# Fewer expert weight tiles converted ahead, and later; the scatter table zeroed at the end of attention

### What does this kernel compute?

```python
mod = (silu(c) @ wmod).reshape(B, 6, 1, 2048)
sa, ca, ga, sb, cb, gb = mod[:, 0..5]            # ga, gb: magnitude at least 0.25
h = layernorm(x) * (1 + ca) + sa
x = x + ga * attention(h, wq, wk, wv, wo)        # softmax over all 4096 keys
h = layernorm(x) * (1 + cb) + sb
# ffn(h):
top_v, top_i = top_k(h @ router_w + router_b, 2); w = softmax(top_v)
out = sum over the two experts e of w_e * silu(h @ expert_w[e] + expert_b[e])
y = h + out @ proj_w + proj_b
x = x + gb * norm_w * y / rms(y)
```

### What does the change do?

The number of converted tiles goes from 43 (every third) to 26 (every fifth). The conversions are no longer issued as K and V tiles are evicted, but behind the scatters of the first six token tiles in the output projection, four or five after each. The eight writes of zeros into `xs`, 4 MB each, are no longer spread over the loads of `wmf`; four follow the K/V load that is issued when group 4 is done, four the one after.

```diff
-NCV = 43
+NCV = 26
@@ SyncE's queue, for k in range(96)
-                if k % 8 == 7 and k < 64:
-                    if k == 7:
-                        sp.wait_ge(s_con, 1)
-                    sp.dma_start(out=bass.AP(xs, k // 8 * T * D, [[D, 128], [128 * D, 8], [1, D]]),
-                                 in_=zero[:, :].unsqueeze(1).to_broadcast([128, 8, D])).then_inc(s_z, 16)
                 if k % 12 == 5 and k // 12 + 1 < NG:
...
+                    if gg >= 5:
+
+                        sp.wait_ge(s_con, 1)
+                        for e in range(4 * (gg - 5), 4 * (gg - 4)):
+                            sp.dma_start(out=bass.AP(xs, e * T * D, [[D, 128], [128 * D, 8], [1, D]]),
+                                         in_=zero[:, :].unsqueeze(1).to_broadcast([128, 8, D])).then_inc(s_z, 16)
@@ GpSimd's queue
             def convert(c):
                 g.dma_start(out=bass.AP(wbs, c * 128 * DC * EC, [[DC * EC, 128], [1, DC * EC]]),
-                            in_=bass.AP(expert_w, 3 * c * 128 * DC * EC,
+                            in_=bass.AP(expert_w, 5 * c * 128 * DC * EC,
                                         [[DC * EC, 128], [1, DC * EC]])).then_inc(s_cv, 16)
-            for c in range(NCV):
-                g.wait_ge(s_kvev, 1 + 112 * c // NCV)
-                convert(c)
@@ load_weights
-                            in_=bass.AP(wbs if w % 3 == 0 else expert_w,
-                                        (w // 3 if w % 3 == 0 else w) * 128 * DC * EC,
+                            in_=bass.AP(wbs if w % 5 == 0 else expert_w,
+                                        (w // 5 if w % 5 == 0 else w) * 128 * DC * EC,
@@ the scatters, for tc in range(8), after the two of tile tc
+                for c in range(NCV * tc // 6, NCV * (tc + 1) // 6) if tc < 6 else ():
+                    convert(c)
```

### What did one profiled run look like?

One profiled execution on the slowest core, in us unless ns is written; L12 is line 12 of the kernel. 1 busy time (PEld: TensorE's weight loads), 2 busy tenths in 40 slices (PEclk: granted clock), 3 DMA queues, 4 the chain that ended last, 5 costly groups with the idle time before them and its releaser, 6 DMA issues.

```text
span 2272.5 us, 47077 instructions; the slowest of 8 cores (2220.8 to 2272.5 us)
## 1 busy us (share of the span) xinstructions
PE 1861.3 (82%) x17557; PEld 1200.4 (53%) x17557; DVE 922.9 (41%) x1708; ACT 949.5 (42%) x1554; POOL 198.3 (9%) x391
## 2 busy tenths in 40 slices
PE   0223999999998989899999899935789999991886
PEld 0121444444444656666666564414578888880433
DVE  0533044434302455455432215776633333330455
ACT  0110122222212989788798892427512222220222
POOL 1120000000001000000000000122111111110110
PEclk9999999999999999999999999966899999995899
DMA  8899766757544889889751862679497888978354
GB/s 145 179 195 189 134 140 140 157 116 162 117 108 143 272 247 293 241 260 300 221 177 39 92 133 99 198 205 254 108 180 166 189 188 196 196 139 218 116 188 157
DMA packets 144382, 397.56 MB, mean 175 GB/s; under 512 B 39520, under 2 KB 79712, under 8 KB 122848
## 3 DMA queue, kind: packets, MB, share of 16 engines
q0 software_dynamic: 42080, 164.68, 37.7%
q1 hardware_dynamic: 83264, 204.43, 29.6%
q10 hardware_dynamic: 18816, 25.43, 3.2%
HBM read 419.94 MB, written 114.57 MB: 235 GB/s over the span
## 4 chain that ended last, share of the span: by engine, by line
PE 65%; DMA 21%; DVE 6%; issue 3%; ACT 3%; SPq 1%; DVEq 0%; POOL 0%; ACTq 0%; POOLq 0%
PE ps L768 13%; PE ps L822 10%; PE p L695 8%; PE ps L685 8%; PE ps L814 8%; DMA eo<-eos 5%; PE p L660 4%; PE ps L914 4%; DMA wmf<-wmod 3%; PE p L965 3%; DMA xin<-xb 3%; DMA ks<-kst 2%; DMA wk<-wk_t 2%; PE ps L771 2%; DMA wm_bf<-wmod 2%
## 5 line engine op out<-in xcount | busy, mean ns | idle before, releaser
L1441 ACT ACTIVATE pt<-ps,bias_g 128x1024 bf16<-128x1024 f32 x512 | 555.2, 1114 | 85.1 <-PE ps L685 83.4
L695 PEld LDWEIGHTS p<-vg,pt 128*128 128x128 bf16 x4096 | 274.8, 98 | 157.2 <-issue 52.1
L695 PE MATMUL p<-vg,pt 128*128 128x129 bf16 x4096 | 321.0, 221 | 33.1 <-DVE avs L1051 32.6
L685 PE MATMUL ps<-qu,kg 128*128 128x512 bf16 x1024 | 309.1, 384 | 9.8 <-ACT pt L1441 8.5
L1328 DVE COPY wc<-wr 128x2048 bf16 x240 | 164.2, 695 | 265.2 <-PE ps L771 258.5
L768 PE MATMUL ps<-wc,xt 128*128 128x128 bf16 x3840 | 257.8, 220 | 10.5 <-DVE wc L1328 8.7
L1480 ACT ACTIVATE eos<-ps 128x128 bf16<-128x128 f32 x368 | 102.3, 280 | 336.4 <-PE ps L771 303.7
L768 PEld LDWEIGHTS ps<-wc,xt 128*128 128x128 bf16 x3840 | 216.6, 98 | 26.8 <-issue 10.9
L814 PE MATMUL ps<-hring,wk 128*128 128x512 bf16 x768 | 174.5, 384 | 0.0
L822 PE MATMUL ps<-wv,hring 128*128 128x512 bf16 x768 | 169.2, 379 | 0.0
L660 PE MATMUL p<-hown,wq 128*128 128x512 bf16 x512 | 164.1, 379 | 1.9 <-DVE qmx L1026 1.8
(11 more groups left out here) (233 smaller groups left out, 1952.4 us busy)
## 6 DMA issues: line engine op xcount, KB each, us to landing
wmf<-wmod SPq DMA_DIRECT2D x64, 1024.0 KB, 9.0
wr<-expert_w POOLq DMA_DIRECT2D x85, 512.0 KB, 13.6
xin<-xb SPq DMA_DIRECT2D x32, 1024.0 KB, 12.9
xs<-zero SPq DMA_DIRECT2D x8, 4096.0 KB, 23.0
wbs<-expert_w POOLq DMA_DIRECT2D x43, 512.0 KB, 7.0
wr<-wbs POOLq DMA_DIRECT2D x43, 512.0 KB, 12.3
wm_bf<-wmod POOLq DMA_DIRECT2D x32, 512.0 KB, 17.4
eo<-eos SPq DMA_DIRECT2D x184, 64.0 KB, 8.2
```

The lines of the kernel that those rows point to most:

```text
L685: ins = pe.matmul(PS[:, u % 2 * 2 + i, :], kgs[gg % 2][:, kc * 128:(kc + 1) * 128], qu[:, n % 8, :], start=True, stop=True)
L695: ins = pe.matmul(P[qs // 2][:, qs % 2 * 129:qs % 2 * 129 + 129], pt[:, u % 3, i * 512 + qs * 128:i * 512 + (qs + 1) * 128], vgs[gg % 2][: ...
L1441: a.activation(pt[:, u % 3, :], PS[:, u % 2 * 2:(u % 2 + 1) * 2, :], AF.Exp, bias=bias_g[:, gg % 2:gg % 2 + 1], scale=float(1.0 / np.sqrt( ...
```

### How long did it take before?

| | us |
|---|---|
| time, median of 3 runs (lowest to highest) | 2403.16 (2245.13 to 2442.14) |
| the profiled execution, its own time | 2274.11 |
| span of its slowest core | 2272.5 |
| PE busy in that span | 1861.3 (82%) |
| ACT busy | 949.5 (42%) |
| DVE busy | 922.9 (41%) |
| queue q0 (GpSimd's), share of 16 DMA engines | 37.7% |
| queue q1 (SyncE's), share of 16 DMA engines | 29.6% |

### What was expected?

TensorE was taken to set the pace in the K and V stage and attention, the DMA engines at the hand-over. The terms -10 - 15 + 50 + 10 = +35 us on the profiled 2274 us gave 2310 us, range 2255 to 2400 us.

### What happened to the run time?

Run time went up by 4.6%.

The changed kernel took 2371.07 us (median of 5 runs, 2346.41 to 2506.82), the kernel before, run beside it, 2259.42 us (2245.13 to 2442.14). The ratio, with disturbed runs left out on both sides, is 1.0459, 95% interval 1.0392 to 1.0525: slower by 4.6%, about 104 us. The profiled executions took 2346.41 us after and 2274.11 us before.

The account below looks back on a forecast made before the run.

Parts of the forecast that it names:

- K and V: K and V stage: the 43 conversions leave, TensorE no longer held by late stores of K; 10 us back.
- Attention: Attention: zeros leave the time when modulation rows arrive, so half the waits of VectorE and TensorE go; 15 us saved.
- The match in the experts: Expert stage: 17 more tiles come in float32, the reserve takes most of it; 10 us added.
- The term of the hand-over: Output projection to experts: 26 conversions, some 89 us, less 31 us free, leave about 58 us over; 50 us counted.
- the price of a conversion: Hand-over: 0.5 MB costs about 3.4 us of all engines, read from the software queue in the K and V stage.
- The free time: Hand-over, 1430 to 1515 us: DMA engines free 36% of 85 us, so 31 us of conversions fit in.
- Order in GpSimd's queue: Hand-over: about 58 us of conversions hang over ahead of the last scatters in the same queue, then gathers and first weights.
- The strongest way to end on the other side: Hand-over: conversions overlap the projection's small transfers better than busy shares tell; overhang 20 us, time 2260 us; no separate chance.

### Why was the prediction wrong?

The main cause of the loss: 26 conversions put into the stretch from the output projection to the first expert matmul, the hand-over, lengthen it by 98 us (198.7 to 296.8 us, median of the cores). They keep the DMA engines busy 102 us there, and the stores, the bias load and the reading back of the routed table, which the experts wait for, go through the same engines; the reading back starts 104 us later. With the same 26 conversions back in the K and V stage, and all else as changed, the stretch took 199.7 us and the kernel 0.9990 of the time before (0.9963 to 1.0016).

- **The direction and the place were right.** The prediction forecast a loss at the hand-over that outweighs the gains elsewhere, +35 us in all; the timed runs show about +104. The gains came nearly as forecast. K and V became 9 us shorter (10 forecast), and ScalarE's wait for stores of K, the reason given, fell from 28.8 us to nothing that the trace lists. Attention became 21 us shorter (15 forecast): VectorE's wait for the modulation rows fell from 36.6 to 5.4 us.
- **The match in the experts was partly luck.** They became 12 us longer (10 forecast). But in three other kernels with the same 26 tiles converted ahead this stage took 496 to 516 us, 21 to 41 us over before.
- **The term of the hand-over was mis-sized: 50 us forecast, 98 measured.** The prediction took 26 conversions at 3.4 us of all engines, 89 us, less 31 us in which the engines were free in the projection; of the 58 us left it counted 50. On the core with the longest span the same sum came to 102 us for the conversions, plus 24 us by which all other transfers took longer, less 32 us of idle time that was filled: 94 us. So three things failed: the price of a conversion (13 us), the slowing of the other transfers, which was put at nothing (24 us), and the 8 us taken off without a reason.
- **The price came from a stage where conversions are spaced out.** There 3.4 us was a fair reading: by their own packets the 43 conversions took 3.5 us of all engines each in the K and V stage. Among the transfers of the hand-over one took 3.9 us, and back to back with almost nothing beside it 4.7 us.
- **The free time was filled, and paid for by others.** The engines' idle time in that stretch fell by 32 us, from 73 to 41 us, about the amount counted on. But the other transfers needed about that much more engine time, so in effect the stage grew by nearly the time of the conversions themselves. On one core each, in us:

| kernel | conversions' or copies' own time | other transfers, longer by | idle time, shorter by | hand-over, longer by |
|---|---|---|---|---|
| 26 conversions (the change) | 102 | 24 | 32 | 94 |
| 13 conversions | 48 | 30 | 35 | 43 |
| 26 copies from bf16 | 61 | 32 | 31 | 62 |

The first three must add up to the last, since the stage is busy plus idle time; what the runs show is that the second and third nearly cancel. By the median of the cores 13 conversions added 46 us, 3.5 us a tile against 3.8 with 26. And with all 26 issued behind the last scatter, where no projection is left to overlap, the hand-over was 298.9 us, hardly longer than with most of them inside the projection.

- **The loss goes with the bytes, unless it is the cast.** A conversion reads 1 MB and writes 0.5 MB, 39 MB for 26. Hand-over added: 98 us for 39 MB, 46 us for 19.5 MB (13 conversions), 61 us for 26 MB (26 copies from bf16, which read half as much and don't cast): 2.3 to 2.5 us per MB. The last kernel changes bytes and cast at once, so the two aren't told apart. With conversions alone, 2.16 MB were written in 20 us and twice that read, 324 GB/s per core with all eight cores at it. The Trainium skill, HBM Reference, section "Specifications (TRN2)", gives about 358 GB/s per core as the share of the memory; the measured rate is near it, but no run here shows that the memory rather than the engines is the limit.
- **Order in GpSimd's queue was not the cause.** The prediction had the scatters wait behind conversions in that queue. With no scatter behind any conversion the projection was short again (123.1 us), and the hand-over just as long; the wait that ended last there was for the conversions themselves. A second candidate was in the trace: SyncE's queue with its pieces of 256 bytes and GpSimd's with packets of up to 32 KB sent about one packet for one, and the issue of one `h2` store took 57.1 us. With conversions in packets of 2 KB that issue fell to 18.9 us and the hand-over was 305.1 us: others waited instead.
- **The strongest way to end on the other side** was that the conversions overlap better than busy shares tell. They did not: 102 us of conversions made the stage 94 us longer on the same core.

What stays open: how much of the 98 us would come back if SyncE's queue, which ends last in the changed kernel, issued the bias load and the reading back ahead of what held it up (the conversions had landed 51 us before the first expert matmul); whether the cast, the reading or the memory sets the 4.7 us of a conversion back to back; and the attention's gain, which was 15 to 21 us in all six kernels with the late zeros, while no kernel moved the zeros alone.

### What carries over to other kernels?

A background transfer's price has to be taken at the rate at which it will run: the same copy that costs 3.2 to 3.5 us of the engines when it is spaced out cost 3.9 us among other transfers and 4.7 us back to back on all cores. A DMA share of 64% is not 36% to be had: here 31 to 35 us of idle time were filled, but the other transfers took 24 to 32 us longer, and 26 and 13 conversions cost 3.8 and 3.5 us each of the stage's length. Background work belongs where the bounding engine is not waiting for transfers, and no more of it than fits: with 26 conversions in the K and V stage TensorE stayed busy 99.4 of 100 us, with 43 it was 90.5 in the same stretch.

### What did the runs show of the hardware?

- Two queues with work shared the engines more nearly by packets than by bytes: 960 packets against 1171 in 56 us with 8.32 against 0.34 MB, and 3019 against 2995 with 6.33 against 1.79 MB when the packets of 32 KB were cut to 2 KB.
- A DMA issue can block its queue: the issue of one store of 2048 pieces of 256 bytes took 57.1 us, where such an issue mostly took 0.5 to 1.5 us before, and the later transfers of that queue waited.
- A conversion DRAM to DRAM of one tile went as 16 packets of 32 KB written, so that a packet's time on one engine is also the tile's time on all 16: 3.2 us in a stretch where they were spaced out (26 in the K and V stage), 3.9 us in the hand-over, 4.7 us back to back on all eight cores. The same copy from bf16, with half the bytes read and no cast, took 2.3 us in the hand-over.
- Filling the engines' idle time slowed the other transfers: SyncE's queue moved the same 19568 packets and 22.15 MB in 72 us of engine time before and in 88 us beside 26 conversions.
